# A decoder kernel: whole heads turned on TensorE where a sequence runs alone, two VectorE steps by reduction, constants on ScalarE's queue, and a new order for all engines

## The chip, the core and the metric

The kernel runs on one core of a Trainium2 chip. The metric is the device time of one execution, in microseconds. It was run three times.

## The reference

Sixteen sequences of 128 tokens with 256 features go through a two-layer decoder; each has a context of the same size. `norm` is a layer norm without weights. Cut to what is computed:

```python
h = norm(x + attention(x, w_qkv, w_out))         # 16 heads of 16, causal
h = norm(h + causal_cross(h, ctx, ctx))          # 16 heads, raw features, no projection
h = norm(h + moe_attention(h))                   # 16 experts mix q, k, v and o; one head of 128
h = norm(h + grouped_attention(h, Wq, Wk, Wv, Wo))   # 16 query heads, 4 key heads, causal
h = norm(h + linear_attention(h, ctx, relu features))
h = norm(h + swiglu_with_top2_lora(h))           # 704 wide, 8 LoRA experts of rank 16
```

All of it is float32.

## The kernel before

The work on a sequence is cut into five stages, and each stage into steps. Stage A is the first self-attention and the cross-attention, M the expert attention, C the context side of the linear attention (keys, values, their sum), B the grouped attention and the query side of the linear attention, F the feed-forward. A step is named by stage, sequence and step: "A8 sc1" are the cross-attention scores of sequence 8. The stages of several sequences run interleaved: while B works on sequence 7, A works on sequence 9 and F on sequence 6.

The order is written out by hand for each engine, in strings such as `HEAD_PE`, `ORDER_PE` and `TAIL_PE`. The head is the filling of the pipeline, the order is repeated for ten turns (`FROM, TO = 7, 17`) with sequence numbers that count on, and the tail drains it. Each engine works its own list strictly in turn and waits on semaphores, so a step that waits holds up every step behind it on its engine. On PE each entry also names the PSUM banks it opens; `opened` waits until the last reader of that bank is done.

An attention of A or B goes like this. PE writes the scores of 16 heads into four banks (`sc`). VectorE adds the mask bank by bank (`mk`, L1207) and takes the maxima (`mx`, L1213). ScalarE takes 16 exponentials (`ex`, L976). VectorE turns the probabilities (`tp`, L1228) into the tile `probsT`, and PE multiplies them with the values (`pv`, L621). VectorE turns blocks of 32 by 32, with ten instructions for the lower triangle of blocks, each of which covers all heads. Three attentions have no other one beside them: the two of A0 at the start and that of B15 at the end. There the banks are turned two and two in twenty instructions of half the length, so that the first half needs only half of the exponentials (`alone`). `rr` (L1234, L1235) spreads the inverse sums over the heads' features, and PE turns them (`rT`). `F z` on VectorE (L1428, L1429) works the LoRA ranks of the down projection.

SyncE (SP) issues all loads. A first block loads constants, the first sequence and the first weights; at its end all engines meet at a barrier. Then `moe_weights` and `context_weights` follow on SP after the loads of A1. `c_k` on PE, the first step of stage C, waits in its first turn for all seven context weights:

```python
def c_k():
    if C.turn == 0:
        pe.wait_ge(w_x, 16 * 7)
```

Of the kernel before, what the change touches and what calls it, by code (L numbers as in the profile page):

```python
# [52 lines left out]
M6 o.3 | F7 xT@7 | C6 kv@4 | F7 r@60 | F7 b.0@2 | B6 xT@7 | F7 b.1@3 | F7 b.2@5 | F7 b.3@1 | B6 q@6 | A5 pv1@3
B6 v@4 | A5 oT@7 | F7 rT@3 | B6 k@5 | A4 v@4 | A4 q@6 | F7 l.0@0 | F7 l.1@5 | F7 l.2@6 | B6 sc@0273 | M5 xT@4
F7 b.4@5 | M5 lg@4 | F7 l.3@6 | F7 l.4@7 | A4 k@2 | F7 d.0@40 | F7 d.1 | M5 wT@1 | F7 d.2 | F7 b.5@1 | M5 wb@2563
F7 l.5@7 | F7 d.3 | F7 d.4 | A4 sc0@5271 | M5 e.0@6 | M5 e.1 | M5 e.2 | M5 e.3 | M5 e.4 | F7 d.5 | B6 rT@1 | B6 pv@7
M5 e.5 | B6 pj@1 | A4 rT@7 | M5 e.6 | M5 e.7 | A4 pv0@7 | B6 xT4@3 | M5 qkT@2 | A4 pj@7 | B6 q4@1 | M5 s@7 | F7 z
# [3 lines left out]
A12 xT@7 | M11 ao@0 | B10 nd@51 | A12 sc1@3042 | M11 o.0@6 | M11 o.1 | M11 o.2 | M11 o.3 | B10 pj4@3 | C11 k@6
C11 v@3 | B11 xT@7 | F10 xT@5 | B11 q@4 | C11 fk@0756 | F10 b.0@3 | B11 v@5 | F10 r@02 | F10 b.1@4 | C11 kv@7
B11 k@4 | A12 pv1@1 | F10 b.2@0 | F10 rT@3 | A12 oT@4 | A13 q@7 | A13 k@1 | A13 v@3 | F10 l.0@4 | F10 l.1@7
F10 l.2@0 | B11 sc@2365 | M12 xT@7 | F10 b.3@1 | M12 lg@0 | F10 b.4@7 | F10 b.5@2 | F10 d.0@40 | F10 d.1 | F10 d.2
M12 wT@3 | F10 l.3@5 | M12 wb@3271 | F10 l.4@6 | F10 l.5@3 | A13 sc0@7526 | M12 e.0@3 | M12 e.1 | M12 e.2 | B11 rT@5
M12 e.3 | M12 e.4 | B11 pv@7 | M12 e.5 | A13 rT@6 | M12 e.6 | M12 e.7 | B11 pj@1 | M12 qkT@2 | A13 pv0@7 | F10 d.3
M12 s@5 | B11 xT4@3 | A13 pj@1 | M12 pT@2 | B11 q4@3 | F10 d.4 | F10 d.5 | B11 fq@6732 | M12 ao@1 | A13 xT@5 | F10 z
B11 nd@37 | A13 sc1@0152 | C12 k@6 | C12 v@4 | M12 o.0@3 | M12 o.1 | B11 pj4@7 | M12 o.2 | M12 o.3 | F11 xT@1
F11 r@07 | F11 b.0@6 | F11 b.1@3 | C12 fk@1652 | F11 b.2@4 | B12 xT@6 | C12 kv@2 | B12 q@6 | A13 pv1@5 | B12 v@1
# [10 lines left out]
M14 e.5 | M14 e.6 | M14 e.7 | B13 pj@4 | M14 qkT@5 | A15 rT@2 | A15 pv0@7 | M14 s@2 | B13 xT4@7 | F12 z | M14 pT@4  # L80
B13 q4@6 | A15 pj@2 | B13 fq@3167 | M14 ao@4 | B13 nd@31 | A15 xT@4 | C14 k@7 | A15 sc1@2605 | C14 v@4 | M14 o.0@3
M14 o.1 | B13 pj4@0 | M14 o.2 | M14 o.3 | F13 xT@1 | C14 fk@6704 | F13 b.0@5 | F13 b.1@2 | C14 kv@1 | F13 b.2@4
F13 r@05 | A15 pv1@7 | F13 b.3@6 | A15 oT@3 | B14 xT@0 | F13 rT@2 | B14 q@7 | B14 v@4 | B14 k@0 | F13 l.0@2
F13 l.1@3 | F13 l.2@5 | M15 xT@0 | B14 sc@2173 | F13 l.3@5 | M15 lg@4 | F13 b.4@2 | F13 d.0@40 | F13 d.1 | F13 l.4@7
M15 wT@1 | F13 b.5@2 | M15 wb@5167 | F13 d.2 | F13 l.5@5 | M15 e.0@1 | M15 e.1 | M15 e.2 | M15 e.3 | M15 e.4 | M15 e.5
M15 e.6 | M15 e.7 | B14 rT@7 | B14 pv@6 | M15 qkT@1 | B14 pj@3 | C15 k@6 | C15 v@5 | M15 s@3 | F13 d.3 | B14 xT4@2
M15 pT@7 | F13 d.4 | B14 q4@1 | F13 d.5 | B14 fq@1763 | M15 ao@2 | F13 z | B14 nd@61 | C15 fk@7304 | M15 o.0@2
M15 o.1 | B14 pj4@1 | M15 o.2 | M15 o.3 | F14 xT@4 | C15 kv@7 | F14 r@50 | B15 xT@4 | F14 b.0@5 | B15 q@3 | B15 v@6
B15 k@2 | F14 rT@4 | B15 sc@7162 | F14 b.1@4 | F14 b.2@3 | F14 l.0@1 | F14 l.1@3 | F14 l.2@5 | F14 l.3@6 | F14 b.3@5
B15 rT@1 | F14 b.4@4 | F14 b.5@2 | F14 d.0@37 | F14 d.1 | F14 l.4@1 | F14 l.5@5 | F14 d.2 | B15 pv@4 | B15 pj@1  # L90
F14 d.3 | F14 d.4 | B15 xT4@0 | B15 q4@4 | B15 fq@1524 | F14 d.5 | B15 nd@05 | F14 z | B15 pj4@3 | F15 xT@5 | F15 r@27
F15 b.0@3 | F15 b.1@6 | F15 b.2@4 | F15 b.3@6 | F15 rT@3 | F15 b.4@0 | F15 b.5@5 | F15 l.0@4 | F15 l.1@1 | F15 l.2@4
F15 l.3@2 | F15 l.4@3 | F15 d.0@14 | F15 d.1 | F15 d.2 | F15 l.5@6 | F15 d.3 | F15 d.4 | F15 d.5 | F15 z
"""
# [1467 lines left out]
```

## Time and profile before

| | |
|---|---|
| median of 3 runs | 1324.87 us (1324.11 to 1325.23) |
| the profiled execution's own time | 1324.25 us |
| its span, first to last instruction | 1322.5 us |
| PE busy | 1206.9 us, 91% |
| VectorE (DVE) busy | 1029.0 us, 78% |
| ScalarE (ACT) busy | 733.2 us, 55% |
| GpSimd (POOL) busy | 458.2 us, 35% |

The page also cuts the span into 40 slices. A slice is 33 us. PE is 90% or more busy in 33 of them; the exceptions are the first five slices and the last two, where the pipeline fills and drains.

### The profile page before, as it was taken

To read this page: it belongs to the slowest core of one execution; us is meant where nothing else is said; L and a number is where in the kernel's file an instruction comes from. 1 tells how busy PE (TensorE), PEld (TensorE's weight loads), DVE (VectorE), ACT (ScalarE), POOL (GpSimd) and SP (SyncE) were. 2 spreads that over 40 slices of the span, in tenths; PEclk is the share of its full clock that TensorE was granted. 3 is DMA by queue.
4 is the path that set the end of the run, shared out by engine and by line. 5 is a ranking of instruction groups with operands and counts; after the bars stand their busy time and mean duration, and the time that the engine had idled before them with its cause. 6 is when DMAs were issued, how large, how long until landed. Compare 5 with 4: busy or idle time off the path is not lost. (4 is left out here: it accounts for less than half of the span.)

```text
span 1322.5 us, 26566 instructions
## 1 busy us (share of the span) xinstructions
PE 1206.9 (91%) x9658; PEld 913.9 (69%) x9658; DVE 1029.0 (78%) x2261; ACT 733.2 (55%) x2577; POOL 458.2 (35%) x581
## 2 busy tenths in 40 slices
...
DMA packets 60033, 27.91 MB, mean 21 GB/s; under 512 B 45952, under 2 KB 57984, under 8 KB 59904
## 3 DMA queue, kind: packets, MB, share of 16 engines
...
## 5 line engine op out<-in xcount | busy, mean ns | idle before, releaser
L729 PE MATMUL ps<-wmoe,m_wx 128*128 128x384 f32 x1024 | 343.3, 491 | 0.1
L729 PEld LDWEIGHTS ps<-wmoe,m_wx 128*128 128x128 f32 x1024 | 192.0, 191 | 130.2 <-issue 4.7
L1228 DVE STREAM_TRANSPOSE probsT<-a_probs 32x512 f32<-32x512 f32 (+1 forms) x340 | 227.8, 670 | 5.5 <-ACT a_probs L976 0.8
L1142 POOL TENSOR_TENSOR m_wx<-m_wbc,m_xT 128x512 f32<-128x512 f32 x128 | 161.8, 1269 | 191.1 <-PE ps L729 126.5
L976 ACT ACTIVATE a_probs<-a_probs,a_nmax 128x128 f32<-128x128 f32 x512 | 197.5, 389 | 28.7 <-DVE a_nmax L1213 28.3
L1164 POOL TENSOR_TENSOR f_gu<-f_gu 128x384 f32<-128x384 f32 x96 | 94.2, 995 | 107.1 <-ACT f_gu L1060 107.0
L1228 DVE STREAM_TRANSPOSE probsT<-b_probs 32x512 f32<-32x512 f32 (+1 forms) x170 | 114.0, 670 | 11.0 <-ACT b_probs L976 8.6
L757 PE MATMUL ps<-wmo,m_wbc 128*128 128x256 f32 x512 | 118.9, 383 | 0.0
L1207 DVE TENSOR_TENSOR a_probs<-ps,mask 128x512 f32<-128x512 f32 x128 | 82.9, 681 | 32.5 <-PE ps L611 31.7
L757 PEld LDWEIGHTS ps<-wmo,m_wbc 128*128 128x128 f32 x512 | 95.2, 190 | 15.6 <-issue 1.9
L885 PE MATMUL ps<-f_xT,wgu 128*128 128x128 f32 (+1 forms) x768 | 100.8, 282 | 1.3 <-DVE f_gu L1423 1.3
L1423 DVE TENSOR_TENSOR f_gu<-ps,f_gu 128x512 f32<-128x512 f32 x96 | 65.4, 686 | 46.7 <-PE ps L895 37.8
L976 ACT ACTIVATE b_probs<-b_probs,b_nmax 128x128 f32<-128x128 f32 x256 | 98.8, 388 | 0.4 <-DVE b_nmax L1213 0.3
L895 PE MATMUL ps<-f_rm,wb 128*128 128x256 f32 (+1 forms) x384 | 96.0, 387 | 1.7 <-DVE f_rm L1415 1.4
L885 PEld LDWEIGHTS ps<-f_xT,wgu 128*128 128x128 f32 (+1 forms) x768 | 91.8, 186 | 7.5 <-ACT m_p L969 3.3
L976 ACT ACTIVATION_READ_ACCUMULATOR a_probs<-a_probs,a_nmax 128x1 f32 x512 | 97.0, 189 | 0.0
L1149 POOL TENSOR_TENSOR m_wbc<-m_wbc,m_aoT 128x512 f32<-128x512 f32 x64 | 79.7, 1275 | 22.3 <-ACT m_aoT L969 22.1
L1213 DVE TENSOR_REDUCE a_nmax<-a_probs 128x4 f32<-128x512 f32 x128 | 82.9, 678 | 1.3
L1111 POOL TENSOR_TENSOR a_ve<-a_mv,eps 128x1 f32<-128x1 f32 x32 | 6.1, 189 | 213.7 <-DVE a_mv L1199 213.7
L895 PEld LDWEIGHTS ps<-f_rm,wb 128*128 128x128 f32 (+1 forms) x384 | 64.9, 181 | 18.2 <-issue 5.9
L1055 ACT ACTIVATE f_gu<-ps 128x256 f32<-128x256 f32 x96 | 36.2, 378 | 48.1 <-PE ps L885 25.8
L905 PE MATMUL ps<-f_gu,wad 128*128 128x256 f32 x192 | 61.3, 401 | 0.4 <-POOL f_gu L1164 0.4
...
## 6 DMA issues: line engine op xcount, KB each, us to landing
...
a_xin<-in_x SPq DMA_DIRECT2D x16, 128.0 KB, 2.2
a_cx<-in_ctx SPq DMA_DIRECT2D x16, 128.0 KB, 2.1
...
out<-f_res SPq DMA_DIRECT2D x16, 128.0 KB, 2.0
...
```

The lines of the kernel that those rows point to most:

```text
L729: mm = nc.tensor.matmul(b[:, 0:3 * H0], M.wx[:, n % RING, j * P:(j + 1) * P], wmoe[:, c, G * g + j, :], start=(n == 0 and j == 0), stop=(n ...
L757: mm = nc.tensor.matmul(b[:, 0:D], M.wbc[:, g, j * P:(j + 1) * P], wmo[:, G * g + j, :], start=(g == 0 and j == 0), stop=(g == G - 1 and j ...
L885: mm = nc.tensor.matmul(b[0:w, m * P:(m + 1) * P], wgu[:, c, o:o + w], F.xT[:, c, :], start=(c == 0), stop=(c == KC - 1))
L895: mm = nc.tensor.matmul(b[0:w, m * 2 * P:(m + 1) * 2 * P], wb[:, o:o + w], xam[:, m, :, :], start=True, stop=True)
L976: a = nc.scalar.activation(p, p, ACT.Exp, bias=S.nmax[:, 4 * j + n:4 * j + n + 1], accum_out=S.rsum[:, h:h + 1])
L1142: nc.gpsimd.tensor_tensor(M.wx[:, n % RING, :].rearrange("p (j t) -> p j t", j=G), M.wbc[:, g, :].rearrange("p (j t) -> p j t", j=G), M.xT ...
L1149: nc.gpsimd.tensor_tensor(w, w, M.aoT[:, :].unsqueeze(1).broadcast_to([P, G, P]), ALU.mult).then_inc(M.wa_sb, 1)
L1164: nc.gpsimd.tensor_tensor(g3(f), g3(f), u3(f), ALU.mult).then_inc(F.h_sb, 1)
L1207: nc.vector.tensor_tensor(S.probs[:, j, :].rearrange("p (h k) -> p h k", h=4), bank(step, j)[:, :].rearrange("p (h k) -> p h k", h=4), mas ...
L1213: nc.vector.tensor_reduce(S.nmax[:, 4 * j:4 * j + 4], S.probs[:, j, :].rearrange("p (h k) -> p h k", h=4), AX.X, ALU.max, negate=True).the ...
L1228: v = nc.vector.transpose(probsT[cols, banks, :].rearrange("p g (h q) -> p (g h) q", q=P)[:, :, rows], S.probs[rows, banks, :].rearrange(" ...
L1423: nc.vector.tensor_tensor(F.gu[0:w, :, f % GU, 1:3, :], bank(f"F l.{f}")[0:w, :].rearrange("p (m s t) -> p m s t", m=2, s=2), F.gu[0:w, :, ...
```

## The change

Four edits are made together.

First, where a sequence runs alone (A0's two attentions and B15's), PE turns whole heads with 16 transposes into the score banks, bank by bank as the exponentials come, and VectorE copies the four banks to `probsT`.

```python
def probs_turned_alone(S, step, k):
    for g in range(G):
        pe.wait_ge(S.prob, nth(S.prob, G * k + g + 1))
        b = opened(step, S.probT_sb, 2 * k + g // 2 + 1, g)
        for h in range(G):
            mm = nc.tensor.transpose(b[:, h * P:(h + 1) * P], S.probs[:, g, h * P:(h + 1) * P], ident)
        mm.then_inc(alone_ps, 1)
```

It is called at the start of `a_rep0` and in `a_values1` where `A.turn == 0`, and at the start of `b_rep` where `B.turn == SEQS - 1`. On VectorE:

```diff
-                    for a, b in LOWER if alone else LOWER[5 * half:5 * half + 5]:
...
+                    if alone:
+                        for g in (2 * half, 2 * half + 1):
+                            dve.wait_ge(alone_ps, G * (k if S is A else 2) + g + 1)
+                            v = nc.vector.tensor_copy(probsT[:, g, :], bank("A sc0" if S is A and k == 0 else "A sc1" if S is A else "B sc", g)[:, :])
```

Second, `rr` spreads the sums by a reduction over an axis of one element, and `F z` writes its product to PSUM and sums the two halves by a reduction:

```diff
-                    nc.vector.tensor_copy(heads(S.rep[:, :]), S.rsum[:, :].unsqueeze(2).broadcast_to([P, NH, HD])).then_inc(S.rep_sb, 1)
+                    nc.vector.tensor_reduce(heads(S.rep[:, :]), S.rsum[:, :].unsqueeze(2).broadcast_to([P, NH, HD]).unsqueeze(3), AX.X, ALU.max).then_inc(S.rep_sb, 1)
...
-                    then(nc.vector.tensor_tensor(F.zz, bank("F d.0", 0)[:, 0:2 * P].rearrange("p (s t) -> p s t", s=2), F.zz, ALU.mult))
-                    nc.vector.tensor_tensor(F.zz[:, 0, :], F.zz[:, 0, :], F.zz[:, 1, :], ALU.add).then_inc(F.zz_sb, 1)
+                    ha = bank("F d.0", 0)[:, 0:2 * P]
+                    then(nc.vector.tensor_tensor(ha, ha, F.zz.rearrange("p s t -> p (s t)"), ALU.mult))
+                    nc.vector.tensor_reduce(F.zz[:, 0, :], ha.rearrange("p (s t) -> p t s", s=2), AX.X, ALU.add).then_inc(F.zz_sb, 1)
```

Third, the six constants are loaded from ScalarE's queue. SP's part of the first block is `w_qkv` and the four quarters of the first sequence; the other first loads follow behind the barrier (`first_loads`), ahead of the loads of A1 and the expert and context weights. The order of the expert and context weights themselves is as before.

```diff
+                def first_loads():
+                    for b in range(G):
+                        load(blocks(A.cq, b), quadrants(ctx_in, 0)[b, :, :, :, :], A.cq_ld)
+                    load(A.xin[:, :], seq(x, 0), A.x_ld)
+                    load(wo0[:, :, :], w_o0.rearrange("(c p) n -> p c n", p=P), w_o)
+                    load(bo0[:, :], b_o0, w_o)
+                    load(A.cx[:, :], seq(ctx_in, 0), A.c_ld)
```

```diff
             @pre.scalar
             def _(act):
+                def load(dst, src):
+                    act.dma_start(dst, src).then_inc(w_c, 16)
+
+                load(cst[:, :], const)
...
                 act.wait_ge(w_c, 16 * 6)
```

Fourth, all tables are new. The first line of PE's head, before and now:

```diff
-A0 q@4 | A0 k@0 | A0 v@6 | A0 sc0@7241 | A0 rT@5 | A0 pv0@6 | A0 pj@1 | A0 xT@3 | A0 sc1@4731 | A0 pv1@2 | A0 oT@3
+A0 q@7 | A0 k@1 | A0 v@7 | A0 sc0@4125 | C0 k@6 | A0 rT@7 | A0 pv0@1 | A0 pj@2 | C0 v@2 | A0 xT@1 | A0 sc1@4015
```

**PE, the first attention of A0.** From the end of its scores (`a_qe`, `a_qo`) to the first output projection, before:

```order
L611 MATMUL ps<-a_xT,a_qe 128x128 x4
L611 MATMUL ps<-a_xT,a_qo 128x128 x4
L661 MATMUL ps<-wo,b_probs 128x256 x2
L586 MATMUL ps<-cst,a_x 128x128 x2
L670 MATMUL ps<-simsq,m_wbc 128x16 x2
L621 MATMUL ps<-probsT,a_va 32x128 x16
L601 MATMUL ps<-wo,a_qo 128x256 x2
L586 MATMUL ps<-cst,a_x 128x128 x2
```

and now (the helper lines move by a few: L611 is L618, L621 is L637, L595 is L602):

```order
L618 MATMUL ps<-a_xT,a_qe 128x128 x4
L618 MATMUL ps<-a_xT,a_qo 128x128 x4
L602 MATMUL ps<-c_cxT,xqk 128x128 x4
L629 MATMUL ps<-cst,a_probs 128x128 x16
L679 MATMUL ps<-wo,b_probs 128x256 x2
L593 MATMUL ps<-cst,a_x 128x128 x2
L688 MATMUL ps<-simsq,m_wbc 128x16 x2
L637 MATMUL ps<-probsT,a_va 32x128 x16
L608 MATMUL ps<-wo,a_qo 128x256 x2
L608 MATMUL ps<-xv,c_cxT 128x256 x2
```

`C0 k` (`c_cxT,xqk`), which stood behind A1's output projection, is now directly behind A0's first scores, ahead of the sixteen transposes and of everything else of A0; `C0 v` (`xv,c_cxT`) is ahead of `A0 xT`.

**PE, from the turned sums of B15 to its values.** B15's scores stand ahead of this in both. Before, with F14's `b.4`, `b.5` (`wgu`), `d` (`wad`, `wd`) and `l` (`wb`) in between:

```order
L586 MATMUL ps<-cst,b_xT 128x128 x2
L885 MATMUL ps<-f_xT,wgu 128x128 x4
L885 MATMUL ps<-f_xT,wgu 64x128 x4
L905 MATMUL ps<-f_gu,wad 128x256
L908 MATMUL ps<-wd,f_gu 128x256
L905 MATMUL ps<-f_gu,wad 128x256
L908 MATMUL ps<-wd,f_gu 128x256
L895 MATMUL ps<-f_rm,wb 128x256 x2
L895 MATMUL ps<-f_rm,wb 64x256 x2
L905 MATMUL ps<-f_gu,wad 128x256
L908 MATMUL ps<-wd,f_gu 128x256
L621 MATMUL ps<-probsT,b_va 32x128 x16
```

and now, F14's last rows, then the transposes of whole heads:

```order
L927 MATMUL ps<-f_gu,wad 128x256
L930 MATMUL ps<-wd,f_gu 128x256
L927 MATMUL ps<-f_gu,wad 128x256
L930 MATMUL ps<-wd,f_gu 128x256
L927 MATMUL ps<-f_gu,wad 128x256
L930 MATMUL ps<-wd,f_gu 128x256
L917 MATMUL ps<-f_rm,wb 128x256 x4
L917 MATMUL ps<-f_rm,wb 64x256 x2
L629 MATMUL ps<-cst,b_probs 128x128 x16
L593 MATMUL ps<-cst,b_xT 128x128 x2
L637 MATMUL ps<-probsT,b_va 32x128 x16
```

F14's remaining base, LoRA and first three down steps stand between B15's scores and the transposes, where before they were split around `B15 rT` (L586 above); `F14 l.0` to `l.2`, `b.1` and `b.2` now stand ahead of B15's scores.

**VectorE in the repeated turns, from `F l.5` on.** Before:

```order
L1423 TENSOR_TENSOR f_gu<-ps,f_gu 64x2x256
L1213 TENSOR_REDUCE b_nmax<-b_probs 128x4 x2
L1207 TENSOR_TENSOR a_probs<-ps,mask 128x512 x4
L1213 TENSOR_REDUCE b_nmax<-b_probs 128x4
L1213 TENSOR_REDUCE a_nmax<-a_probs 128x4 x4
L1246 STREAM_TRANSPOSE a_xT<-a_xq 128x256
L1234 RECIPROCAL b_rsum<-b_rsum 128x16
L1235 COPY b_xT<-b_rsum 128x256
L1228 STREAM_TRANSPOSE probsT<-b_probs 32x16x32 x10
L1428 TENSOR_TENSOR f_rmT<-ps,f_rmT 128x256
L1429 TENSOR_TENSOR f_rmT<-f_rmT 128x128
L1252 STREAM_TRANSPOSE c_cxT<-a_cq 128x256
```

and now, from `F z` on (`F l.5` and one maximum stand directly ahead):

```order
L1456 TENSOR_TENSOR ps<-ps,f_rmT 128x256
L1457 TENSOR_REDUCE f_rmT<-ps 128x128
L1235 TENSOR_REDUCE b_nmax<-b_probs 128x4
L1229 TENSOR_TENSOR a_probs<-ps,mask 128x512 x2
L1235 TENSOR_REDUCE a_nmax<-a_probs 128x4
L1229 TENSOR_TENSOR a_probs<-ps,mask 128x512 x2
L1235 TENSOR_REDUCE a_nmax<-a_probs 128x4 x3
L1273 STREAM_TRANSPOSE a_xT<-a_xq 128x256
L1261 RECIPROCAL b_rsum<-b_rsum 128x16
L1262 TENSOR_REDUCE b_xT<-b_rsum 128x256
L1255 STREAM_TRANSPOSE probsT<-b_probs 32x16x32 x5
L1279 STREAM_TRANSPOSE c_cxT<-a_cq 128x256
```

`F z` moved from behind B's ten transposes to ahead of A's masks, and `A ct` (`c_cxT`) from behind to between them. On PE `F d.5`, for which `F z` waits, moved from behind `M e.4` to ahead of `A sc0`. Otherwise the repeated turn on PE changes in a few neighbours (`M pT` at its start and not its end, `A rT` one step earlier ahead of `B pj`). In the head, on PE, `A1 sc0` moved ahead of `M0 wT`, and `A1 rT`, `A1 pv0`, `A1 pj`, `A1 xT` and `A1 sc1` moved in among `M0 e.3` to `M0 e.6`; before, `A1 sc1` came behind all of M0's experts and `M0 ao`. ScalarE loads an activation table 62 times in the program, before 80 times.

## Rows read from the trace of the kernel before

**Rows 1.** Busy time by stretch: start and end, length, then each engine.

```profile
core 0: us, PE busy (x) PEld busy (x) DVE busy (x) ACT busy (x) POOL busy (x), PEclk, DMA share, GB/s
78.90:146.60 67.70, 56.20 (x399) 40.83 (x396) 39.35 (x85) 26.00 (x109) 19.85 (x24) 0.85 0.04 9
596.30:671.20 74.90, 73.59 (x608) 55.76 (x604) 63.42 (x138) 47.01 (x163) 28.41 (x36) 1.00 0.05 10
971.20:1198.80 227.60, 218.57 (x1761) 165.30 (x1757) 189.47 (x408) 129.84 (x468) 83.79 (x108) 1.00 0.03 7
1198.80:1248.10 49.30, 48.20 (x299) 34.97 (x299) 23.85 (x57) 19.43 (x67) 20.73 (x24) 1.00 0.01 4
1248.10:1276.30 28.20, 17.73 (x114) 14.29 (x118) 18.14 (x37) 11.10 (x42) 2.89 (x3) 0.82 0.00 1
1276.30:1322.50 46.20, 32.57 (x221) 25.05 (x220) 18.10 (x47) 13.11 (x29) 12.46 (x18) 0.90 0.02 7
```

**Rows 2.** PE in order of time, head: start, length, instruction, [idle before].

```profile
35.92 2.08 PE L661 MATMUL ps<-wo,b_probs 128*128 128x256 f32 x4 [16.63 <-DVE a_x L1235]
46.33 0.58 PE L611 MATMUL ps<-c_cxT,a_qe 32*128 32x128 f32 x8 [1.12 <-ACT a_qo L1029]
...
62.50 1.93 PE L621 MATMUL ps<-probsT,a_vc 128*32 128x128 f32 x32 [14.30 <-issue]
...
78.88 1.65 PE L729 MATMUL ps<-wmoe,m_wx 128*128 128x384 f32 x2
...
146.56 1.65 PE L729 MATMUL ps<-wmoe,m_wx 128*128 128x384 f32 x2
```

**Rows 3.** SP's issues in order of time; last row: microseconds to landing.

```profile
11.10 0.47 SPq L435 DMA_DIRECT2D bo<-in_b_o  x1
...
17.70 4.39 SPq L487 DMA_DIRECT2D wmoe<-in_moe_qkv  x8
...
22.61 13.54 SPq L487 DMA_DIRECT2D xqk<-in_x_qk  x1
...
39.57 0.43 SPq L487 DMA_DIRECT2D xf<-in_x_f  x1
...
xf<-in_x_f SPq DMA_DIRECT2D x1, 128.0 KB, 7.7
```

**Rows 4.** VectorE and ScalarE in order of time, A0's two attentions.

```profile
26.27 8.99 DVE L1228 STREAM_TRANSPOSE probsT<-a_probs 32x256 f32<-32x256 f32 x20 [0.79 <-ACT a_probs L976]
...
55.36 0.39 ACT L976 ACTIVATE a_probs<-a_probs,a_nmax 128x128 f32<-128x128 f32 x1
```

**Rows 5.** By line: ns min/median/max, first and last start; two groups of all instructions.

```profile
L1235 DVE COPY a_x<-a_rsum x16: 293/294/1350, 35.6 to 1149.5; 128x256 f32<-128x256 f32 x16
L1235 DVE COPY b_xT<-b_rsum x16: 293/872/958, 152.3 to 1266.3; 128x256 f32<-128x256 f32 x16
...
L1207 DVE TENSOR_TENSOR a_probs<-ps,mask x128: 627/681/693, 19.3 to 1167.0; 128x512 f32<-128x512 f32 x128
...
L470 DVE TENSOR_REDUCE pick<-cst x1: 358/358/358, 5.8 to 5.8; 128x32 f32<-128x128 f32 x1
...
L976 ACT ACTIVATE a_probs<-a_probs,a_nmax 128x128 f32<-128x128 f32 x512 | 197.5, 389 | 28.7 <-DVE a_nmax L1213 28.3
```

**Rows 6.** One repeated turn, in order of time: GpSimd, VectorE, PE.

```profile
676.69 1.27 POOL L1142 TENSOR_TENSOR m_wx<-m_wbc,m_xT 128x512 f32<-128x512 f32 x1 [1.31 <-PE ps L729]
...
677.24 0.87 DVE L1235 COPY b_xT<-b_rsum 128x256 f32<-128x256 f32 x1
678.03 7.16 DVE L1228 STREAM_TRANSPOSE probsT<-b_probs 32x512 f32<-32x512 f32 x10
...
685.71 1.08 PE L621 MATMUL ps<-probsT,b_va 128*32 128x128 f32 x32
```

**Rows 7.** The drain, in order of time: PE, then VectorE.

```profile
1248.12 0.50 PE L611 MATMUL ps<-b_xT,b_qe 32*128 32x128 f32 x8 [0.28 <-DVE b_va L1359]
...
1266.60 0.69 PE L586 MATMUL ps<-cst,b_xT 128*128 128x128 f32 x2 [8.35 <-DVE b_xT L1235]
...
1276.25 1.08 PE L621 MATMUL ps<-probsT,b_va 128*32 128x128 f32 x32
...
1256.96 8.98 DVE L1228 STREAM_TRANSPOSE probsT<-b_probs 32x256 f32<-32x256 f32 x20
```

More of the change, by code:

```diff
@@ L53 @@
[L53 to L57, printed above, removed]
@@ L59 @@
+B6 rT@3 | B6 pv@6 | M5 e.5 | M5 e.6 | A4 rT@7 | B6 pj@6 | M5 e.7 | A4 pv0@2 | B6 xT4@3 | M5 qkT@0 | A4 pj@2 | B6 q4@3
+M5 s@5 | F7 z | B6 fq@3716
 """
 TAIL_PE = """
[L61 to L69, printed above, removed]
@@ L80 @@
[L80 to L89, printed above, removed]
@@ L90 @@
[L90 to L93, printed above, removed]
+C11 k@2 | A12 xT@5 | B10 nd@60 | M11 pT@1 | M11 ao@3 | A12 sc1@7415 | C11 v@3 | M11 o.0@0 | M11 o.1 | B10 pj4@5
@@ L182 @@
-B15 i4 | B15 o4 | F14 y | B15 y4 | B15 nm4 | F14 nm | F15 lg | F15 rt | F15 xm | F15 l.0 | F15 l.1 | F15 l.2 | F15 l.3
-F15 l.4 | F15 l.5 | F15 z | F15 y | F15 nm
+C11 v | A12 mx1.1 | A12 mk1.2 | A12 mk1.3 | A12 mx1.2 | A12 mx1.3 | B10 y4 | B10 nm4 | A12 rr1 | M11 rs | M11 y
+A12 tp1.0 | F10 lg | M11 nm | A12 tp1.1 | F10 rt | B11 va | C11 kb | A12 y1 | F10 xm | B11 mk.0 | A12 nm1 | F10 l.0
+B11 mk.1 | F10 l.1 | B11 mx.0 | F10 l.2 | B11 mk.2 | B11 mk.3 | M12 rt | B11 mx.1 | A13 va | B11 mx.2 | F10 l.3
@@ L205 @@
-F13 h.4 | M15 wx.5 | F13 h.5 | M15 wx.6 | M15 wx.7 | B14 n3 | B14 xb | M15 wa.0 | M15 wa.1 | M15 wa.2 | F13 n
-M15 wa.3 | B14 n4 | C15 vm | M15 n | F14 h.0 | F14 h.1 | F14 h.2 | F14 h.3 | F14 h.4 | B15 n3 | B15 xb | F14 h.5
-F14 n | B15 n4 | F15 h.0 | F15 h.1 | F15 h.2 | F15 h.3 | F15 h.4 | F15 h.5 | F15 n
+A12 n1 | M12 rn | F10 h.0 | F10 h.1 | F10 h.2 | A13 vc | F10 h.3 | F10 h.4 | F10 h.5 | M12 wx.0 | M12 wx.1 | M12 wx.2
+M12 wx.3 | M12 wx.4 | A13 xb | M12 wx.5 | M12 wx.6 | M12 wx.7 | B11 n3 | A13 n0 | F10 n | M12 wa.0 | M12 wa.1 | B11 xb
@@ L652, in a_rep0 @@
                 def a_rep0():
+                    if A.turn == 0:
+                        probs_turned_alone(A, "A sc0", 0)
                     pe.wait_ge(A.rep_sb, nth(A.rep_sb, 1))
```

293 lines of the change are left out of this document (160 added, 133 removed).

## The prediction

> **What bounds the kernel now.** I read the table of stretches first, to see where PE has room. In a repeated turn of 74.90 us PE is busy 73.59 us at the full clock [rows 1]. Only 1.3 us a turn is idle, so no order can give more than some 1.3 x 12 = 16 us there, and a worse one can cost as much. The room lies at the ends. I then read PE in order of time at the head. It waits 16.63 us ahead of A0's turned sums and 14.30 us ahead of A0's second values [rows 2], both for VectorE's twenty transposes, 8.99 us in the first case, and the exponentials ahead of them [rows 4]. In the drain, from B15's scores to B15's values, 28.20 us pass with 17.73 us of PE work, partly at half clock (0.82 on the mean), and 8.35 us of one wait for the sums behind 8.98 us of transposes [rows 1, 7]. Last I read SP's issues, because the new head puts a step with a weight wait near the start.
>
> **The first block.** SP ended its issues at 11.57 us [rows 3], and the barrier behind them let the first transpose go. Five issues stay on SP, so the barrier now waits for the constants and what VectorE does with them. I estimate A0's start some 4 us earlier. This is worth nothing as long as the next point holds, since it ends at a load that does not move: first loads, A1's loads and the barrier's earlier end cancel, and the expert weights are again issued near 17.7 us.
>
> The Trainium skill (DMA: Bandwidth & Descriptors, Issuing engines are not separate DMA queues) says that loads from several engines run on the same 16 DMA engines and that only the sequencer's issue time is saved. By that rule too the late weights land when they did, and only the 4 us at the front are to be had. No row of before has two queues side by side.
>
> **C0 k at the head, the term that speaks against the change.** `C0 k` waits for all seven context weights and now stands ahead of everything A0 does after its first scores. The last of them is issued at 39.57 and lands 7.7 us later, at 47.3 us; the issue of `xqk` alone is held 13.54 us behind the expert weights [rows 3]. Until then PE stands. Then come `C0 k` (eight passes of 128 columns; four of 256 took 2.08 us in this stretch [rows 2], so 2.0) and sixteen transposes. By the same row they cost at most 4.2 us, and I take 3.5, since part of that row is the latency of its last pass. A0's turned sums start at 47.3 + 2.0 + 3.5 = 52.8 us in place of 35.9. The way to A0's second scores keeps its length, 46.33 - 35.92 = 10.4 us, which gives 63.2 us. From there the exponentials ended after 9.4 us [rows 2, 4]; the new mask order costs 1.0; the last bank's four transposes 0.9, its copy 0.7 (as a mask step that reads a bank, 681 ns [rows 5]) and the hand-overs 0.2. That makes 12.2 in place of 62.50 - 46.33 = 16.2. A0's second values start at 75.4 us, before at 62.5: **+12.9 us**. The edit that spares VectorE nine microseconds twice gives 4 us here, and the first time it is hidden by the load.
>
> **From there to M1's first expert.** Before, 78.88 - 62.50 = 16.4 us to M0's first expert, and 67.7 more to M1's [rows 2]. The first part stays, 16.0 us, as `A1 sc0` moves out of the path and one of A1's evacuations moves in. In the second, before, PE was busy 56.20 of 67.70 us at a clock of 0.85 [rows 1], and A1's two softmaxes stood behind M0's experts and output. Now `C0 k`, `C0 v` and `A1 sc0` (about 4 us) are done earlier, and the second softmax of A1 runs under the last experts. Its chain: the first softmax (eight mask and maximum steps of 0.68, 16 exponentials of 0.389 [rows 5], ten transposes, 7.16 us [rows 6]) lets `A1 pv0` start 14 us after M0's first expert, `A1 sc1` follows at 22, its values at 44, and M1's router and first expert 13 later, as before: 57 us. PE's work of 56.20 less 4 us, at full clock some 45, is the floor; 67.7 the ceiling. I take 57: **-11.1 us** for both parts. M1's first expert is then at 148.4, before at 146.6: the head nets +1.8.
>
> **The repeated turns.** `B rr`'s copy takes 872 ns in the median, but 293 at its shortest, and A's copy of the same size 294 [rows 5]: B's began at 677.24 while a product of GpSimd ran from 676.69 to 677.96, and it ended 0.15 behind that [rows 6]. As a reduction of 256 elements it should lie between 358 ns (128 read) and the 680 of 512 [rows 5]: I take 460, so 0.4 saved for B and 0.17 lost for A.
>
> The Trainium skill (SBUF — State Buffer, Who interferes with whom) says that a two-port copy and a GpSimd operation lock each other out for a whole instruction and that a reduction never takes part. The trace agrees on the copy, 872 against 294 ns. If it did not hold for the reduction, B would save nothing.
>
> What hides this is PE: `B pv` starts 0.5 us behind VectorE's last transpose (678.03 + 7.16 = 685.19, 685.71 [rows 6]). Now `F z` (0.7) waits for `F d.5`, which moved ahead of `A sc0`, and stands with `A ct` (0.4) ahead of that last transpose. 0.7 + 0.4 - 0.4 exceeds the 0.5 by 0.2. `C v` moved ahead of `B y4`, which sets `M y` and `B xT` back by 0.3. Sum +0.44 a turn (between -0.6 and +1.3), ten turns: **+4.4 us**. The fewer table loads fall on ScalarE, which is busy 47.0 of 74.9 us [rows 1]: nothing. Three steps of F10 and its `z` now lie ahead of M12 that lay behind it: **+3.3**, of which half comes back below.
>
> **The drain.** From M12 to M15, 227.60 us with 218.57 busy [rows 1] leave 9.0 idle, against 3.9 at a repeated turn's rate. PE's content falls by 1.6, and I give the new tables two thirds of the extra idle, 3.3: **-4.9**. From M15 to B15's scores, F14's `b.1`, `b.2` and `l.0` to `l.2` come in (4.4) and F13's `d.3`, `d.4` go (1.8): **+2.6** on 49.3. From B15's scores to its values, 28.2 now: scores 1.1, masks and exponentials to the fourth bank 10.0, the wait of the third transposed bank for F14 `b.5`'s copy 0.4, eight transposes 0.9, last two copies in part 0.9, hand-overs 0.3: 13.6, **-14.6**. Nine F14 steps, some 8 us, fit below it, and the transposes' copies replace 8.98 us [rows 7]. The last 46.2 us stay.
>
> Sum: 12.9 - 11.1 + 4.4 + 3.3 - 4.9 + 2.6 - 14.6 = -7.4. The profiled execution took 1324.25 us, 0.6 below the median of the runs; so **1316.9 us**.
>
> **Rivals.**
> *The loop turns faster* (17%): the GpSimd lock gone, VectorE is early for `B pv` and PE loses its 0.5 of waits; -0.6 in place of +0.44 a turn takes 10 us more: 1306.5. For it: the lock is in the rows. Against: VectorE has 63.4 busy of 74.9, so the lock mostly ate slack.
> *The loop turns slower, and the kernel with it* (13%): VectorE idles for `F d.5` ahead of `F z`, A's masks and the whole block behind them slide, and `B pv` waits more. At 1.2 more a turn than I say it is 1329; from 1.0 a turn on the change is slower than before.
> *M0 and A1 overlap no better* (8%): 67.7 stays, 1327.6. Against: PE's 11.5 us of idle time there.
> *The drain gives half* (8%): 1324, if F14's steps run out of banks below B15's softmax.
> *C0 k does not hold PE* (4%): the weights land by 25 us; A0 would be 28 us earlier in place of later; the expert weights' own queue stops most: near 1292.
> My forecast, with terms within a few us (1310 to 1323), has 50%.
>
> **The numbers.** A measurement of this kernel tells 0.2%, 2.7 us, from no change. Faster is the forecast, the first and last rival and part of the fourth: 0.76; within 0.2% 0.10; slower 0.14. The range 1303 to 1327 leaves out the last rival, the far half of the first and the worst of the second.
>
> **What would show it.** Right: PE idle from about 16 to 47 us with one wait ahead of L602 on `xqk`, A0's second values near 75, M0's first expert near 91 and M1's near 148, turns of 75.4, `B rr` near 460 ns, B15's scores to values near 14 us. Wrong: A0's sums before 47 us, a turn under 74.9 or over 76, M0 to M1 over 62.

## The result

The changed kernel is slower: 1333.72 us in the median (1332.86 to 1334.78), against 1324.53 us for the kernel before in the same session; the ratio is 1.0069 (1.0052 to 1.0087). The forecast was 1316.9 us, so it missed by 16.8 us and on the wrong side.

The profiled execution took 1332.86 us with a span of 1331.1 us. I cut its span at the same steps as the forecast did (M0's first expert, M1's, M12's, M15's, B15's scores, B15's values). Busy time by stretch, start and end, length, then each engine; it answers to [rows 1]:

```profile
core 0: us, PE busy (x) PEld busy (x) DVE busy (x) ACT busy (x) POOL busy (x), PEclk, DMA share, GB/s
0.00:91.00 91.00, 33.81 (x304) 27.62 (x304) 36.04 (x93) 23.84 (x94) 7.85 (x15) 0.71 0.63 187
91.00:153.40 62.40, 54.60 (x384) 38.61 (x384) 33.23 (x75) 23.72 (x102) 19.73 (x24) 0.87 0.05 10
153.40:994.70 841.30, 816.32 (x6633) 619.28 (x6634) 690.37 (x1517) 486.76 (x1761) 315.12 (x396) 1.00 0.04 10
994.70:1218.00 223.30, 216.44 (x1752) 164.24 (x1750) 183.00 (x409) 128.92 (x470) 83.31 (x106) 1.00 0.03 7
1218.00:1270.10 52.10, 51.16 (x318) 37.66 (x319) 23.28 (x57) 18.49 (x69) 18.99 (x22) 1.00 0.01 3
1270.10:1284.60 14.50, 12.10 (x98) 9.83 (x99) 10.29 (x18) 13.19 (x44) 4.72 (x5) 1.00 0.01 2
1284.60:1331.10 46.50, 32.46 (x220) 25.36 (x220) 18.38 (x47) 11.92 (x26) 10.76 (x17) 0.90 0.02 7
```

| stretch | before | forecast | after | forecast missed by |
|---|---|---|---|---|
| start to M0's first expert | 78.9 | 91.4 | 91.0 | -0.4 |
| to M1's first expert | 67.7 | 57.0 | 62.4 | +5.4 |
| to M12's (eleven turns) | 824.6 | 832.3 | 841.3 | +9.0 |
| to M15's | 227.6 | 222.7 | 223.3 | +0.6 |
| to B15's scores | 49.3 | 51.9 | 52.1 | +0.2 |
| to B15's values | 28.2 | 13.6 | 14.5 | +0.9 |
| to the end | 46.2 | 46.2 | 46.5 | +0.3 |

The misses add up to 16.0 us. Two stretches hold 14.4 of them: the turns, and M0 to M1.

The head came out near the forecast. PE in order of time (start, length, instruction, [idle before]); it answers to [rows 2]:

```profile
48.48 2.08 PE L602 MATMUL ps<-c_cxT,xqk 128*128 128x128 f32 x8 [30.99 <-DMA xf<-in_x_f]
50.35 2.81 PE L629 MATMUL ps<-cst,a_probs 128*128 128x128 f32 x16
53.66 1.13 PE L679 MATMUL ps<-wo,b_probs 128*128 128x256 f32 x4 [0.50 <-DVE a_x L1262]
...
74.78 1.94 PE L637 MATMUL ps<-probsT,a_vc 128*32 128x128 f32 x32 [0.78 <-DVE probsT L1251]
...
90.98 1.62 PE L749 MATMUL ps<-wmoe,m_wx 128*128 128x384 f32 x2 [2.03 <-issue]
```

`C0 k` holds PE for 31 us, until the last context weight has landed, and A0's second values come at 74.8.

**Where the turns lose.** The first two turns from M1 on last 75.3 and 75.4 us; from the third on they last about 76.8. On PE one gap is new: 1.62 us ahead of `B xT`, where before it was 0.42. Following it back in the turn that begins at 610.6 us (SP, GpSimd, VectorE, PE; start, length):

```profile
641.90 0.34 SPq L564 DMA_DIRECT2D out<-f_res  x1
642.29 1.42 SPq L485 DMA_DIRECT2D a_cx<-in_ctx  x1
643.75 2.56 SPq L485 DMA_DIRECT2D a_xq<-in_x  x4
646.35 2.58 SPq L485 DMA_DIRECT2D a_cq<-in_ctx  x4
648.97 0.60 SPq L485 DMA_DIRECT2D a_xin<-in_x  x1
649.62 0.44 SPq L485 DMA_DIRECT2D c_tokmask<-in_mask  x1
...
651.88 0.63 POOL L1178 TENSOR_TENSOR c_vm<-c_vb,c_tokmask 128x264 f32<-128x264 f32 x1 [4.33 <-DMA c_tokmask<-in_mask]
652.47 0.19 POOL L1133 TENSOR_TENSOR b_ve<-b_mv,eps 128x1 f32<-128x1 f32 x1
...
653.32 0.41 DVE L1225 TENSOR_SCALAR f_x<-f_x,b_mv,b_rstd 128x256 f32<-128x256 f32 x1 [2.40 <-POOL b_rstd L1134]
653.65 3.55 DVE L1255 STREAM_TRANSPOSE probsT<-a_probs 32x512 f32<-32x512 f32 x5
...
659.87 0.44 PE L593 MATMUL ps<-cst,b_x 128*128 128x128 f32 x2 [1.62 <-DVE b_x L1225]
```

The load of the token mask (`C lm`, 0.5 KB) is last in SP's repeated list, behind the store `F st`, which waits for `F nm`, and behind ten loads. It is issued at 649.62 and lands 2.1 us later. GpSimd's `C vm` (the values of the linear attention times the mask) waits for it. `B n4` (`b_ve`, then `b_rstd`: the scale of B's last norm) stands behind `C vm`. VectorE's `B nm4`, which applies that scale, waits for `B n4`; the transposes `A tp1.0` stand behind it, then `M y` and `M nm`, the end of M's norm. PE waits for those ahead of `B xT`. Before, the order was otherwise at two places:

```profile
637.48 0.19 POOL L1111 TENSOR_TENSOR b_ve<-b_mv,eps 128x1 f32<-128x1 f32 x1 [3.33 <-DVE b_mv L1199]
...
638.26 0.63 POOL L1156 TENSOR_TENSOR c_vm<-c_vb,c_tokmask 128x264 f32<-128x264 f32 x1
...
638.92 0.33 SPq L487 DMA_DIRECT2D c_tokmask<-in_mask  x1
```

`B n4` was ahead of `C vm`, and the load at 638.92 was that of the next turn's mask, issued as soon as this turn's was used. The two entries of the lists, before and now:

```diff
 ORDER_SP
-C3 lm | A2 lc | A1 lq | F6 st | A2 lx
+F6 st | A2 lc | A1 lq | A2 lx | C4 lm
 ORDER_POOL
-... M6 wa.3 | B7 n4 | C6 vm | M6 n | A5 n1 ...
+... M5 wa.3 | C5 vm | B6 n4 | M5 n
```

The first two turns are short for another place of the mask load. In the first no store has been issued. In the second, still in the head's order, the mask load is issued at 260.37, directly behind the first store (259.98) and ahead of A's loads. In the third the store is at 335.33 and the mask load behind ten loads at 342.09. The eight turns from M3 to M11 have the wait. The last of the eleven, M11 to M12, takes 76.5 us here and also where the mask load stands in front (below), against 75.2 in the kernel before.

### The profile page after: what moved, and what is told of

Its sections match the earlier page's. It is cut to its first block, busy times and chain, and to the rows that moved or that the text cites. A ratio compares the mean times of both kernels' runs of the same rounds, so it can differ in the third digit from the quotient of the medians.

```text
span 1331.1 us, 26608 instructions
## 1 busy us (share of the span) xinstructions
PE 1216.9 (91%) x9706; PEld 922.6 (69%) x9706; DVE 994.6 (75%) x2213; ACT 706.8 (53%) x2559; POOL 460.5 (35%) x581
## 4 chain that ended last, share of the span: by engine, by line
PE 53%; DVE 26%; SPq 7%; issue 5%; ACT 4%; POOL 3%; DMA 2%; DVEq 0%; POOLq 0%; ACTq 0%
PE ps L749 15%; DVE probsT L1255 14%; PE ps L917 6%; SPq L485 6%; PE ps L602 4%; PE ps L608 4%; PE ps L927 3%; PE ps L777 3%; PE ps L907 3%; PE ps L618 3%; PE ps L930 3%; PE ps L637 2%; PE ps L593 2%; DMA c_tokmask<-in_mask 1%; PE ps L737 1%
## 5 line engine op out<-in xcount | busy, mean ns | idle before, releaser
L1255 DVE STREAM_TRANSPOSE probsT<-a_probs 32x512 f32<-32x512 f32 x300 | 210.4, 701 | 10.1 <-ACT a_probs L998 5.9
L1255 DVE STREAM_TRANSPOSE probsT<-b_probs 32x512 f32<-32x512 f32 x150 | 105.2, 702 | 12.1 <-ACT b_probs L998 10.0
L991 ACT ACTIVATE a_qe<-ps 128x256 f32<-128x256 f32 x16 | 6.1, 384 | 115.6 <-PE ps L593 115.6
```

The costliest lines, as they stand in the source:

```text
L1255: v = nc.vector.transpose(probsT[cols, :, :].rearrange("p g (h q) -> p (g h) q", q=P)[:, :, rows], S.probs[rows, :, :].rearrange("p g (h k ...
```

## The experiments

All times of one experiment are read as ratios to the kernel before, run beside it on the same chip. Against the changed kernel (1.0069) a difference is the quotient of the two ratios. I give it in microseconds; with intervals of some 0.17% on either side it is good to about 3 us. Where it matters, the stretches of the profiled executions stand beside it.

**The mask load in front.** In the changed kernel:

```diff
-F6 st | A2 lc | A1 lq | A2 lx | C4 lm
+C4 lm | F6 st | A2 lc | A1 lq | A2 lx
```

> The changed kernel with one entry of SP's repeated list moved: C lm, the load of the token mask, goes from behind F st and the twelve loads of A to the front of the list. Theory (mask load): in the changed kernel the mask lands at 651.8 us in the turn that begins at 610.6, GpSimd's C vm starts at 651.88, B n4 stands behind it, and PE waits 1.62 us ahead of B xT from the turn on in which the first F st comes. Without that wait a turn is 75.4 us in place of 76.8: some 10 turns, -13 to -15 us, 1319 to 1321 us; the idle ahead of B xT falls to some 0.3 us. Rival (the new orders of VectorE, F z and A ct ahead of the last transposes, are what makes a turn long): no change within 2 us, turns stay at 76.8. Rival (the store ahead of the loads makes A's loads late): no change either.

Measured: 0.9986 (0.9973 to 0.9998), 11.0 us less than the changed kernel. Turns last 75.3 to 75.4 us up to M11, and M1 to M12 takes 830.0 in place of 841.3. The idle time ahead of `B xT` and the release of `C vm`:

```profile
643.44 0.63 POOL L1178 TENSOR_TENSOR c_vm<-c_vb,c_tokmask 128x264 f32<-128x264 f32 x1 [1.93 <-DVE c_vb L1371]
...
652.36 0.44 PE L593 MATMUL ps<-cst,b_x 128*128 128x128 f32 x2 [0.26 <-DVE b_x L1225]
```

The mechanism is shown. The 13 us at least that I expected counted ten turns; only eight had the wait, at 1.4 us each on the mean.

**GpSimd's order alone.** In the changed kernel, SP untouched:

```diff
-C5 vm | B6 n4 | M5 n
+B6 n4 | C5 vm | M5 n
```

> The changed kernel with two neighbours of GpSimd's repeated list exchanged: B n4 ahead of C vm, as before the change; SP's list is left as it is, so the mask still lands late. Theory (mask load, passed on by the queue behind C vm on GpSimd): B n4 no longer waits for the mask; VectorE's first transposes of A start with the last exponential, some 1.2 us earlier, B xT follows: turns of 75.5 to 75.8, -9 to -13 us, 1321 to 1325 us. If the mask alone did it through C vm and C kv, and not through B n4: no change. Rival (VectorE's orders): no change.

Measured: 0.9987 (0.9976 to 0.9998), 10.9 us less than the changed kernel; turns of 75.3 to 75.6. The mask is as late as it was, and it costs almost nothing. So the loss needs both: a late load, and the norm step queued behind the instruction that waits for it.

**SP's new order in the kernel before.** Its mask load goes behind the store and the loads, in the loop (head and tail of SP's list are fitted to that: `C3 lm` leaves the head, and the tail has `C13 lm` and `C14 lm` behind `A15 lx`):

```diff
-C3 lm | A2 lc | A1 lq | F6 st | A2 lx
+F6 st | A2 lc | A1 lq | A2 lx | C4 lm
```

> The kernel before with SP's repeated list in the order of the changed kernel (F st, then A's loads, then the mask of the next turn's context stage). Theory: the mask then lands near 638.6 us in the turn that begins at 596.3, just behind B n4, which stands ahead of C vm there; C vm slips by under 1 us and C kv has room: 0 to +2 us, 1324.5 to 1327. Rival (the list of SP alone costs a turn 1.5 us, whatever GpSimd's order): +14 us, 1339.

Measured: 1.0049 (1.0032 to 1.0066), +6.5 us: neither the 0 to 2 us of the theory nor the 14 of the rival. The repeated turns bear the theory out: they last 74.7 to 75.1 us, as before, with `B n4` ahead of `C vm`. What costs is one turn in the drain, M12 to M13, with 85.9 in place of 78.8 us. There the store waits for an `F nm` that the tail puts late, and behind `C vm` stands another norm step, `M n`:

```profile
1017.87 0.34 SPq L558 DMA_DIRECT2D out<-f_res  x1
...
1024.61 0.43 SPq L487 DMA_DIRECT2D c_tokmask<-in_mask  x1
...
1026.80 0.63 POOL L1156 TENSOR_TENSOR c_vm<-c_vb,c_tokmask 128x264 f32<-128x264 f32 x1 [9.73 <-issue]
1027.39 0.19 POOL L1111 TENSOR_TENSOR m_ve<-m_mv,eps 128x1 f32<-128x1 f32 x1
...
1028.78 0.69 PE L586 MATMUL ps<-cst,b_x 128*128 128x128 f32 x2 [4.46 <-DVE b_x L1203]
```

It is the same chain, once, with a larger price. (The profiled execution is 9.4 us longer than that of the kernel before: 7.1 in this turn, less 0.9 in the other stretches, and 3.2 ahead of M0's first expert, where the edit changes nothing and where no cause is shown.)

**`C0 k` later.** In the changed kernel, PE's head:

```diff
-A0 sc0@4125 | C0 k@6 | A0 rT@7 | A0 pv0@1 | A0 pj@2 | C0 v@2 | A0 xT@1 | A0 sc1@4015
+A0 sc0@4125 | A0 rT@7 | A0 pv0@1 | A0 pj@2 | A0 xT@1 | A0 sc1@4015 | C0 k@6 | C0 v@2
```

> The changed kernel with C0 k and C0 v moved on PE from their places in A0's first attention to directly behind A0 sc1, so that the wait for the context weights (to 48.5 us) lies under the second attention's exponentials. Theory (C0 k holds A0): A0's turned sums start near 27 in place of 50, sc1 near 38, the second values near 55 in place of 76, M0's first expert near 71 in place of 91: -18 to -21 us, 1313 to 1316 us. Rival (the expert weights or A1's loads are what the head really waits for, so the gain stops there): under 8 us gained.

Measured: 0.9919 (0.9902 to 0.9936), 19.9 us less than the changed kernel. `C0 k` now waits 12.46 us, mostly under the exponentials, and M0's first expert comes at 73.8. It was expected near 71: ScalarE is done with the exponentials at 45.4, `C0 k` starts at 49.4, and the second attention's transposes stand behind it and `C0 v`:

```profile
25.80 1.60 PE L679 MATMUL ps<-wo,b_probs 128*128 128x256 f32 x4
...
49.40 2.08 PE L602 MATMUL ps<-c_cxT,xqk 128*128 128x128 f32 x8 [12.46 <-DMA xf<-in_x_f]
...
52.97 2.54 PE L629 MATMUL ps<-cst,a_probs 128*128 128x128 f32 x16
```

**The context weights first.** In the changed kernel:

```diff
-                        moe_weights()
                         context_weights()
+                        moe_weights()
```

> The changed kernel with the seven context weights loaded ahead of the nine expert weights; all else as changed, C0 k stays behind A0's first scores. Theory (C0 k waits for weights queued behind the experts'): the issue of xqk is no longer held 13.5 us, the last context weight lands near 30 in place of 48.4, C0 k starts there, A0's second values come 14 to 18 us earlier; the expert weights land by 60, ahead of M0's first expert near 75: -13 to -18 us against the changed kernel, 1316 to 1321. Rival (the 13.5 us of xqk's issue are its own): it lands after 40, gain under 8 us. Rival (the experts' weights become the wait): PE idle ahead of M0 e.0, gain under 8 us.

Measured: 0.9895 (0.988 to 0.9911), 23 us less than the changed kernel; 18.5 us by the spans of the two profiled executions. By the spans the gain is at the upper end of the estimate, by the ratios above it. From issue to landing `xqk` now takes 4.0 us, where the changed kernel's page has 21.0, and PE:

```profile
29.30 2.07 PE L602 MATMUL ps<-c_cxT,xqk 128*128 128x128 f32 x8 [11.98 <-DMA xf<-in_x_f]
```

So the 13.5 us in [rows 3] were the queue in front of `xqk`, not `xqk`.

**Turning on PE alone.** The kernel before, with `probs_turned_alone` in A0's two attentions and nothing else.

> The kernel before with the first edit alone, for A0's two attentions (transposes of whole heads on PE in place of VectorE's twenty); the tables and B15 as before. Theory (the edit shortens A0's own chain, which nothing else holds there): the sums 6 us earlier, the second values another 4: M0's first expert near 69 in place of 78.9, -9 to -11 us, 1314 to 1317. Rival (what PE and the copies take, at half clock, eats it): under 4 us gained.

Measured: 0.9964 (0.9952 to 0.9976), -4.8 us, M0's first expert at 73.5 in place of 78.9. From A0's first scores to its sums it takes 13.6 in place of 17.8 us, from the second scores to the second values 11.8 in place of 16.2. That is 8.6 us of the 10 expected. In this run the steps between run slower (sums to second scores 12.1 in place of 10.4 us) and A0 starts 1.2 us later. PE's clock over these attentions:

```profile
core 0: us, PE busy (x) PEld busy (x) DVE busy (x) ACT busy (x) POOL busy (x), PEclk, DMA share, GB/s
19.30:35.50 16.20, 8.17 (x56) 5.95 (x57) 9.41 (x18) 6.26 (x32) 0.00 (x0) 0.59 0.99 386
47.10:58.70 11.60, 6.38 (x51) 4.25 (x48) 7.96 (x13) 6.26 (x32) 0.00 (x0) 0.50 0.56 85
```

Half the full clock (1.2 GHz of 2.4) is granted. Four transposes take 1.11 us there and ScalarE's four exponentials 1.54, so ScalarE still sets the pace.

**The reduction alone.** The kernel before, `rr` as a `tensor_reduce`.

> The kernel before with rr's copy as a reduction over an axis of one element, nothing else. The instruction takes 420 ns beside GpSimd's product and alone, in place of 872 and 294. Theory (PE bounds the repeated turn; B pv has no idle time ahead of it there): 0 to -1.5 us over the kernel, turns of 74.8 to 74.9. Rival (VectorE's 0.45 us a turn was on the path): -5 us, turns of 74.45.

Measured: 1.0009 (0.9999 to 1.0018): nothing gained. The turns last 74.9 us as before, though the instruction takes the same time at every place:

```profile
L1235 DVE TENSOR_REDUCE a_x<-a_rsum x16: 419/420/421, 35.5 to 1147.7; 128x256 f32<-128x256 f32 x16
L1235 DVE TENSOR_REDUCE b_xT<-b_rsum x16: 419/420/421, 152.1 to 1264.5; 128x256 f32<-128x256 f32 x16
```

Against [rows 5], B's 872 ns are 420, A's 294 are 420. What VectorE lost beside GpSimd's product was not on the path.

**The constants alone.** The kernel before, constants on ScalarE's queue, first loads behind the barrier.

> The kernel before with the third edit alone: constants on ScalarE's queue, SP's first block cut to w_qkv and the first sequence, the rest behind the barrier. Expected: A0's first projection at 10.0 in place of 12.6 us and everything behind it as much earlier, -2 to -3 us, 1322. Rival (loads behind the barrier, x and w_o, come too late for A0's sums): 0 or above.

Measured: 0.9985 (0.9976 to 0.9994), -2.0 us. A0's first projection starts at 10.1 in place of 12.6 us. In the profiled execution only 0.4 us of this is left at M0's first expert.

**B15 turned by VectorE again**, in the changed kernel.

> The changed kernel in which B15's probabilities are again turned by VectorE's twenty transposes; A0's two stay on PE, tables as changed. Theory (the drain's gain came from the new order, with F14 below B15's softmax and the transposes started at the second bank, and little from PE's transposes): the first ten transposes run from 1277.0 to 1281.4, the others behind rr until 1286.4, B15's values 2 to 4 us later: +2 to +4 us, 1336 to 1338. Rival (turning on PE is what gave it): +8 to +9 us, 1342.

Measured: 1.0126 (1.0109 to 1.0143), +7.6 us against the changed kernel: my own theory was too low here, and its rival nearly right. VectorE's first ten transposes start at 1282.34, not when the second bank is ready, because the list has `F14 l.3` and `l.4` ahead of them:

```profile
1281.73 0.69 DVE L1450 TENSOR_TENSOR f_gu<-ps,f_gu 128x512 f32<-128x512 f32 x1 [0.17 <-PE ps L915]
1282.34 4.47 DVE L1255 STREAM_TRANSPOSE probsT<-b_probs 32x256 f32<-32x256 f32 x10
...
1292.03 1.94 PE L637 MATMUL ps<-probsT,b_va 128*32 128x128 f32 x32 [3.75 <-issue]
1294.67 2.04 PE L608 MATMUL ps<-wo,b_qo 128*128 128x256 f32 x4 [0.70 <-DVE b_qo L1267]
```

Scores to values is 20.0 us in place of 14.5, and behind the 8.7 us of idle time PE's values and projection take 1.94 and 2.04 in place of 1.08 and 1.10. So the 13.7 us gained in this stretch split into 8.2 from the new order and 5.5 from PE's transposes, as long as VectorE's list has `F14 l.3` and `l.4` there; a list written for transposes on VectorE was not tried. From the values to the end it takes 50.8 us in place of 46.5, at a granted clock of 0.80 in place of 0.90. That is not all the edit's: kernels with the same steps and order there took up to 49.2.

**`A ct` back behind B's transposes**, on top of the mask load in front:

```diff
-B6 tp.0 | A3 ct | B6 tp.1
+B6 tp.0 | B6 tp.1 | A3 ct
```

> The kernel of the first experiment (mask load in front) with A ct on VectorE back behind B's last transposes in the repeated turns. Theory (A ct and F z ahead of those transposes are what makes B pv wait 0.14 us behind a step it otherwise follows with no gap): the idle ahead of B pv goes, turns of 75.1 to 75.2 in place of 75.35, -1.5 to -2.5 us, 1321.5. Rival (PE waits elsewhere, for A nm0 ahead of A xT, as much longer): no change.

Measured: 0.9956 (0.994 to 0.9973), where the kernel of the first experiment had 0.9986. The turns are 75.1 us in place of 75.35, and the idle time ahead of `B pv` is gone. The turns give 2.2 us; the ratios differ by 4.0, and their intervals touch. So the turns show the effect, and the rest of the difference is not shown to be the edit's.

**The first settled causes together.** Mask load in front and context weights first:

> The changed kernel with the mask load in front and the context weights ahead of the expert weights; C0 k stays behind A0's first scores. Expected: the two gains add, -11 and -22 us: 1300 to 1304 us. If one hides the other (the mask's wait comes back with an earlier head): 1310.

Measured: 0.9809 (0.9792 to 0.9826), 1301.68 us: they add. With `C0 k` behind `A0 sc1` as well:

> The changed kernel with three things together: the mask load at the front of SP's repeated list, the context weights loaded ahead of the expert weights, and C0 k and C0 v behind A0 sc1 on PE. Expected: the sum of the first two (-11 and -22 us), and -4 us more, since C0 k would otherwise still wait from 17.3 to 29.3 us where the exponentials end at 25.4: 1296 to 1301 us. Rival (the third is worth nothing once the weights are early): as the kernel with the first two, 1300 to 1304.

Measured: 0.9815 (0.9798 to 0.9831), 1300.89 us: nothing more. Its rival was right about the time and wrong about why. The step itself gives what the theory said: M0's first expert comes at 64.9 in place of 69.3. But M0 to M1 takes 66.1 in place of 62.8. VectorE's list has `A2 xt` ahead of `A1 tp0.0`, A1's first transposes, and `A2 xt` waits for a load of A2 that SP issues behind all weights:

```profile
72.69 0.45 DVE L1273 STREAM_TRANSPOSE a_xT<-a_xq 128x256 f32<-128x256 f32 x1 [8.35 <-DMA a_xq<-in_x]
```

With `C0 k` in its old place that wait is 4.40 us and ends at 73.32, so the load lands at nearly the same time in both. A1's transposes start at 73.73 behind it, and `A1 pv0` starts 16.8 us after M0's first expert in place of 14.2. It is the pattern of the mask load again. Moving `A2 xt` was not tried.

**PE's idle time in M0 filled**, in the changed kernel, turn 0 only (and likewise eight ahead of `M pT`):

```diff
+                    b = opened("M qkT", M.qkT_sb, 1)
+                    if M.turn == 0:
+                        for _ in range(16):
+                            nc.tensor.transpose(b[:, 0:P], ident, ident)
                     pe.wait_ge(M.qkv_sb, nth(M.qkv_sb, 1))
```

> The changed kernel with idle time of PE in M0 filled: sixteen transposes of the identity ahead of M0 qkT (1.78 us idle there) and eight ahead of M0 pT (0.97 us idle), into the banks that these steps open, overwritten at once. No result is changed. Theory (PE's clock falls behind that idle time: granted 0.84 in the 5.7 us with 2.6 busy, then 0.56 over the next 9.6 us, in which C0 kv takes 3.6 in place of 1.9 us and M0 o.0 3.8 in place of 1.9): C0 kv, o.0 and o.1 run at the full clock, M0's first expert to M1's 58 in place of 62.4 us, -4 us, 1330. Rival (the transfers of the late weights in that stretch, or the steps themselves, make it long): no change or +0.5.

Measured: 1.0051 (1.0037 to 1.0065), 2.4 us less than the changed kernel, with intervals that overlap. The profile is plainer. PE in the changed kernel, then in this one:

```profile
121.78 0.44 PE L593 MATMUL ps<-cst,m_qkv 128*128 128x128 f32 x2 [1.78 <-ACT m_qkv L1028]
...
125.69 3.59 PE L807 MATMUL ps<-c_vm,b_probs 128*128 128x33 f32 x16
129.09 9.62 PE L777 MATMUL ps<-wmo,m_wbc 128*128 128x256 f32 x32
138.64 1.08 PE L637 MATMUL ps<-probsT,a_vc 128*32 128x128 f32 x32
```

```profile
119.26 1.91 PE L757 MATMUL ps<-cst 128*128 128x128 f32 x16
...
125.74 1.97 PE L815 MATMUL ps<-c_vm,b_probs 128*128 128x33 f32 x16
127.55 7.15 PE L785 MATMUL ps<-wmo,m_wbc 128*128 128x256 f32 x32
135.67 1.08 PE L637 MATMUL ps<-probsT,a_vc 128*32 128x128 f32 x32 [0.97 <-issue]
```

The granted clock over the same 9.6 us, first changed, then filled:

```profile
core 0: us, PE busy (x), PEclk, DMA share, GB/s
125.70:135.30 9.60, 9.60 (x34) 0.56 0.15 31
...
125.70:135.30 9.60, 8.96 (x48) 1.00 0.16 31
```

Only the first gap was filled. The eight transposes ahead of `M pT` start at 123.62, behind 0.88 us of idle time, because their bank is the one from which ScalarE still reads the scores; they set `C0 kv` back by 0.6 us. `C0 kv` and M0's output take 4.1 us less; 1 us of that returns as a wait ahead of `A1 pv1`, and M0 to M1 is 60.0 in place of 62.4 us. In eight other kernels of this document with the new tables and no filling it is 61.1 to 63.5 (66.1 in the one where VectorE waits for A2's load), so the clock of these steps is shown, and the size of the gain rests on one execution. The transfers are the same in both (0.15 and 0.16), so they are not the cause. The Trainium skill (TensorE: Matmul & The Clock Gate, Part 1: The HAM clock gate) says that TensorE runs at 1.2 GHz when it has been idle and at 2.4 GHz once it has been kept busy. The trace agrees: 0.56 behind the idle time, 1.00 when the longest gap is filled.

**The best of it.** The changed kernel with the mask load in front, the context weights first and `A ct` moved back:

> The changed kernel with the mask load in front, the context weights ahead of the expert weights, and A ct behind B's transposes in the repeated turns. Expected: the gain of the third, 2 to 4 us, on top of the kernel with the first two: 1297 to 1300. If the three don't add: 1301 to 1302.

Measured: 0.9783 (0.9768 to 0.9798), 1297.40 us, 2.2% faster than the kernel before. With the filling:

> The kernel of the line above with the filling transposes in M0 as well. Expected by the clock theory: another -4 us, 1293 to 1296; by its rival: no change.

Measured: 0.9777 (0.9761 to 0.9792), 1297.21 us: no difference. `C0 kv` does run at the full clock (2.06 us in place of 3.59), but M0's `o.0` behind it takes 3.59 us where it is 1.89 at the full clock: from 107.4 to 110.9 us the granted clock is 0.52, near the level of 1.2 GHz, and again from 127.6 to 134.5, around M1's first expert. M0 to M1 is 62.2 us in place of 61.1. So in this kernel the filling didn't hold the clock through the stretch, and the gain of the first filled kernel did not repeat.

## Why the prediction was wrong

**The repeated turns: wrong, and this decides it.** The term was +0.44 a turn, from VectorE's order. It is the size that the first two turns show (75.3 and 75.4 against 74.9), and `A ct` ahead of B's transposes makes up a good half of it (0.25 us), as the experiment on it shows. What the step left out is SP's and GpSimd's lists. I costed what moved on PE and VectorE and never read where `C lm` and `F st` stand on SP, nor that `C vm` and `B n4` had changed places. Their wait costs about 1.4 us a turn in eight turns, 11 us in all. The rival of a slower loop has about the right price (1.2 more a turn), but its mechanism, `F z` behind `F d.5`, is not what happened. That VectorE idles for `F d.5` is true, 36.0 us at 14 places; but it is the same 36.0 in the kernel with the mask load in front, where the turns last 75.35 us. So this idle time is no part of the 1.4 us. The rival was given 13%. What makes up the other 0.2 us of the 0.44 is open. (Its two terms as written, 0.2 and 0.3, make 0.5.)

**F10's steps ahead of M12: too large.** With the mask load in front M1 to M12 takes 830.0 us, where the forecast had 832.3. The ten turns from M1 to M11 are 4.1 us longer than before, 4.4 were forecast. The last, M11 to M12, is 76.5 in place of 75.2: this term is 1.3 us where 3.3 were taken. So 2 us of the mask's price are hidden in the total.

**M0 to M1: wrong in the floor.** The forecast set 57 us, from a chain on VectorE and ScalarE, with PE's content at the full clock beside it. PE was busy 54.6 us at a clock of 0.87, and the last steps ahead of `A1 pv1` follow one another with no gap, at 0.56: there PE was the bound. `A1 pv0` came 14.2 us behind M0's first expert (forecast 14) and `A1 sc1` 22.5 (22); the values came 47.7 behind it where I had 44, and from there M1's first expert took 14.8 where I had 13. In the filled kernel the values come at 45.3, so by that one execution about 2.4 us of the 3.7 are PE's clock and 1.3 the chain on VectorE and ScalarE. What makes up the last 1.8 us is open. M0's first expert ran at a clock of 0.50 too (5.46 us), but `A1 pv0` behind it came when forecast.

**The head: right in its mechanism, the number partly by luck.** `C0 k` waits for the last context weight, 48.5 us (forecast 47.3), and A0's values come at 74.8 (75.4). Between them two misses cancel: the sums start at 53.7 (52.8), and from there the second scores take 8.7 us, not the 10.4 of the kernel before. A0's first projection starts 2.6 us earlier, not 4. That the load order is the cause is shown twice, by moving the step and by moving the loads. The Trainium skill's rule on issuing engines (DMA: Bandwidth & Descriptors, Issuing engines are not separate DMA queues), as the prediction used it, held: the late weights landed no earlier (48.4 us, and 49.0 with the constants alone moved, in place of 47.3), and the constants alone gave 2.0 us by the ratio, 0.4 by the spans of the profiled executions.

**`rr`: 420 ns where 460 were taken.** That the reduction takes no part in the lock held, and so did the cover: alone it gained nothing. My first rival, a faster loop by this lock, is refuted.

**The drain: right within 1 us in each stretch.** M12 to M15 -4.3 (-4.9), to B15's scores +2.8 (+2.6), B15's scores to its values -13.7 (-14.6).
